# Operand buffers at multiples of 2048 bytes, loads in another order, and work moved between VectorE, GpSimd and ScalarE in a decoder layer

## The diff under test

Small buffers (ident, flag_row, two statistics buffers and a 176-element filler) move from ahead of the feed-forward operands to behind them, so that the operands stand at multiples of 2048 bytes. SyncE's queue issues the x, token and context loads in another order, with two token buffers in place of one, and stores the first weight sums earlier in its queue. The prep and W loads are given max_dma_last_dim=4096 (rows of 4096 bytes); the second prep load waits for the second projection, and W for the first row factors. Each layer's four weight sums are done in two halves at other places of VectorE's order. The second residual sum goes to GpSimd. Output chunk 3 is handled in two parts, parts 2 to 4 are normalized by ScalarE, and the moments of the odd and even chunks have buffers of their own. The factor helper on GpSimd is told its buffers by arguments; that, the semaphores and the declarations are left out here.

```diff
@@ -97,8 +97,9 @@
 OUT_PAIRS = TT // 2
-LAST_PARTS = [(0, 2), (2, 3), (3, 4)]
-STORES = CHUNKS - 1 + len(LAST_PARTS)
+PARTS = [(1, 0, 4), (0, 0, 4), (3, 0, 2), (3, 2, 4), (2, 0, 2), (2, 2, 3), (2, 3, 4)]
+ACT_PARTS = (2, 3, 4)
+STORES = len(PARTS)
 WARM_UP = 2
...
@@ -145,11 +146,7 @@
         a_blk = [sb(f"a_blk{i}", [P, HALF, T], F32R) for i in range(A_SLOTS)]
-        ident = sb("ident", [P, P])
         res2 = sb("res2", [P, TT, D])
-        stats[0:2] = [sb(f"stats{i}", [P, TT, 6]) for i in range(2)]
-        flag_row = sb("flag_row", [1, P])
-        sb("to_next_line", [P, 176])
...
@@ -211,6 +208,13 @@
             U2 = sb("U2", [P, HALF, T])
+            ident = sb("ident", [P, P])
+            flag_row = sb("flag_row", [1, P])
+            stats[0:2] = [sb(f"stats{i}", [P, TT, 6]) for i in range(2)]
+            stats[3] = sb("stats3", [P, TT, 6])
+            mv[3] = sb("mv3", [P, TT, 2])
+            rstd[3] = sb("rstd3", [P, TT])
+            shift[2:4] = [sb(f"shift{i}", [P, TT]) for i in (2, 3)]
             fin = [RT2[:, h * DK:(h + 1) * DK, :].rearrange("p k (t d) -> p (k t) d", d=D) for h in range(2)]
...
@@ -343,37 +347,46 @@
-            load_xT(1)
-            load_ctx(1)
-            for n in range(CHUNKS - 1):
-                if n + 2 < CHUNKS:
-                    load_xT(n + 2)
-                sp.wait_ge(res1_made, 2 * (n + 1))
-                sp.dma_start(xt[:, :, :], x_tok[n + 1]).then_inc(got_xt, 16)
-                if n + 2 < CHUNKS:
-                    load_ctx(n + 2, LAST_KEYS if n + 3 == CHUNKS else T)
-            def keep_x2T(n):
-                sp.wait_ge(x2T_copied, n + 3)
-                sp.dma_start(x2T_d[n], x2T_all[:, n, :, :].rearrange("p k t -> p (k t)")).then_inc(x2T_kept[n], 16)
+            def load_xt(n):
+                if n >= 2:
+                    sp.wait_ge(res1_made, 2 * (n - 1))
+                sp.dma_start(xt[n % 2][:, :, :], x_tok[n]).then_inc(got_xt[n % 2], 16)
...
+            load_xT(1)
+            load_ctx(1)
+            load_xT(2)
+            load_xt(1)
+            load_xT(3)
+            load_xt(2)
+            load_ctx(2)
+            load_xt(3)
+            load_ctx(3, LAST_KEYS)
+            keep_sums(0)
+            def keep_x2T(n):
+                sp.wait_ge(x2T_copied, n + 3)
+                sp.dma_start(x2T_d[n], x2T_all[:, n, :, :].rearrange("p k t -> p (k t)")).then_inc(x2T_kept[n], 16)
             def load_look(i):
...
-            def store(n, made, t0, t1):
-                sp.wait_ge(out_made, made)
+            def store(j):
+                n, t0, t1 = PARTS[j]
+                if j in ACT_PARTS:
+                    sp.wait_ge(act_made, ACT_PARTS.index(j) + 1)
+                else:
+                    sp.wait_ge(out_made, j + 1 - sum(a < j for a in ACT_PARTS))
                 sp.dma_start(out[n, :, t0 * D:t1 * D], fin[n % 2][:, t0:t1, :]).then_inc(stored, 16)
             keep_x2T(0)
-            keep_sums(0)
             keep_sums(1)
...
@@ -432,28 +444,46 @@
...
+            def second_residual(n):
+                pool.wait_ge(x1_made, n + 1)
+                pool.wait_ge(u_copied, n + 1)
+                if n:
+                    pool.wait_ge(x2_made, n)
+                nc.gpsimd.tensor_tensor(res2[:, :, :], res1[n % 2][:, :, :], ub[n % 2][:, :, :], ALU.add).then_inc(res2_made, 1)
...
                     nc.gpsimd.dma_start(prep[layer][:, half, :, :, :].rearrange("p k o t -> p (k o t)"),
-                                        ffn_w[:, c:c + HALF * F]).then_inc(got_prep[layer], 16)
+                                        ffn_w[:, c:c + HALF * F], max_dma_last_dim=4096).then_inc(got_prep[layer], 16)
...
@@ -473,34 +503,38 @@
             load_prep(0)
+            pool.wait_ge(kv_done, 2)
             load_prep(1)
-            nc.gpsimd.dma_start(W[:, :], ffn_w[:, W1:H1]).then_inc(got_W, 16)
-            factors(0, 0, 0)
-            factors(0, 1, 2)
-            factors(1, 0, 4)
-            factors(0, 2, 6)
-            factors(1, 1, 8)
+            first_factors(0, 0)
+            nc.gpsimd.dma_start(W[:, :], ffn_w[:, W1:H1], max_dma_last_dim=4096).then_inc(got_W, 16)
+            second_residual(0)
+            first_factors(1, 2)
             load_block(2)
+            second_factors(0, 4)
+            second_residual(1)
             pool.wait_ge(prep_stored[0], 16)
             load_block(0)
+            first_factors(2, 6)
             load_block(1)
+            second_factors(1, 8)
+            second_residual(2)
             nc.gpsimd.dma_start(W_out[:, :], ffn_w[:, W3:WCOLS]).then_inc(got_W_out, 16)
-            factors(0, 3, 10)
-            factors(1, 2, 12)
-            factors(1, 3, 14)
+            first_factors(3, 10)
+            second_factors(2, 12)
+            second_residual(3)
+            second_factors(3, 14)
             for g in range(A_SLOTS, LAYERS * STEPS):
...
                 if g == 2 * STEPS + A_SLOTS - 1:
-                    factors(2, 0, 16)
-                    factors(2, 1, 17)
-            factors(2, 2, 18)
-            for part, (t0, t1) in enumerate(LAST_PARTS):
-                factors(2, 3 + part, 19 + part, t0, t1)
+                    third_factors(0)
+                    third_factors(1)
+            for j in range(2, STORES):
+                third_factors(j)
             pool.wait_ge(flag_made, 1)
...
...
@@ -628,6 +662,8 @@
                         gated_hi(s, B21, R21, i - 1 - HALF, i - 1)
+                    if s == 0 and i == 14:
+                        act.wait_ge(res2_made, CHUNKS)
                     if i >= 14:
...
@@ -747,6 +783,15 @@
+            for j in ACT_PARTS:
+                n, t0, t1 = PARTS[j]
+                place, f = 2 + n % 2, fin[n % 2]
+                act.wait_ge(norm_ready[2], j + 1)
+                for t in range(t0, t1):
+                    a = nc.scalar.activation(f[:, t, :], f[:, t, :], ACT.Identity, scale=rstd[place][:, t:t + 1],
+                                             bias=shift[place][:, t:t + 1])
+                a.then_inc(act_made, 1)
             act.wait_ge(flag_made, 1)
...
@@ -848,14 +894,6 @@
-            def second_residual(n, first=False):
-                dve.wait_ge(x1_made, n + 1)
-                dve.wait_ge(u_copied, n + 1)
-                if not first:
-                    dve.wait_ge(x2_made, n)
-                nc.vector.tensor_tensor(res2[:, :, :], res1[n % 2][:, :, :], ub[n % 2][:, :, :], ALU.add).then_inc(res2_made, 1)
             def second_moments(n):
...
@@ -865,50 +903,58 @@
                 nc.vector.reciprocal(rden[:, 2 * half:2 * half + 2], y_ps[:, :, D]).then_inc(den_step, 1)
-                dve.wait_ge(got_xt, 16 * (n + 1))
+                dve.wait_ge(got_xt[n % 2], 16 * (n // 2 + 1))
                 dve.wait_ge(den_step, done)
...
                     t = 2 * half + b
-                    s = nc.vector.scalar_tensor_tensor(res1[n % 2][:, t, :], y_ps[:, b, 0:D], rden[:, t:t + 1], xt[:, t, :],
+                    s = nc.vector.scalar_tensor_tensor(res1[n % 2][:, t, :], y_ps[:, b, 0:D], rden[:, t:t + 1], xt[n % 2][:, t, :],
                                                        ALU.mult, ALU.add)
...
                 dve.wait_ge(res1_made, 2 * (n + 1))
+                if n:
+                    dve.wait_ge(norm_ready[0], n)
                 moments(0, n, res1[n % 2])
-            def weight_sums(layer):
+            def weight_sums(layer, second):
...
-                dve.wait_ge(got_prep[layer], 32)
-                nc.vector.tensor_tensor(a22, a21, a22, ALU.add).then_inc(prep_step, 1)
-                nc.vector.tensor_tensor(a21, a11, a21, ALU.subtract).then_inc(prep_step, 1)
-                dve.wait_ge(prep_step, 4 * layer + 1)
-                nc.vector.tensor_tensor(a11, a22, a11, ALU.subtract).then_inc(prep_step, 1)
-                dve.wait_ge(prep_step, 4 * layer + 3)
-                nc.vector.tensor_tensor(a12, a12, a11, ALU.subtract).then_inc(prep_step, 1)
+                if not second:
+                    dve.wait_ge(got_prep[layer], 32)
+                    nc.vector.tensor_tensor(a22, a21, a22, ALU.add).then_inc(prep_step, 1)
+                    nc.vector.tensor_tensor(a21, a11, a21, ALU.subtract).then_inc(prep_step, 1)
+                else:
+                    dve.wait_ge(prep_step, 4 * layer + 1)
+                    nc.vector.tensor_tensor(a11, a22, a11, ALU.subtract).then_inc(prep_step, 1)
+                    dve.wait_ge(prep_step, 4 * layer + 3)
+                    nc.vector.tensor_tensor(a12, a12, a11, ALU.subtract).then_inc(prep_step, 1)
...
                 elu(n + 1)
+                if n == 1:
+                    weight_sums(0, second=True)
+                if n == 2:
+                    weight_sums(1, second=False)
                 first_residual(n, 0)
...
                 cross_biased(n)
-                if n:
-                    second_residual(n - 1, first=n == 1)
                 first_moments(n)
+                if n == 0:
```

(115 more changed lines are left out.)

## The program it belongs to

```python
def linear_attention(x, Wq, Wk, Wv, Wo):
    Q, K, V = elu(x @ Wq.T) + 1, elu(x @ Wk.T) + 1, x @ Wv.T
    num = einsum('bsk,bskm->bsm', Q, cumsum(K[..., :, None] * V[..., None, :], axis=1))
    den = einsum('bsk,bsk->bs', Q, cumsum(K, axis=1))[..., None]
    return num / (den + 1e-6) @ Wo.T

def cross_attention(x, context, Wq, Wkv, Wout, bout):
    ...                     # 16 heads of 64
    mask = j_idx % n_q == i_idx
    attn = softmax(where(mask, sim, max_neg))
    return (attn @ v) @ Wout + bout

def ffn(x):
    h = silu((x @ w1.T) * s1) * ((x @ w2.T) * s2)
    h = gelu((h @ h1.T) * t1)
    h = gelu((h @ h2.T) * t2)
    return (h @ w3.T) * s3

x = layernorm(x + linear_attention(x))
x = layernorm(x + cross_attention(x, ctx))
x = layernorm(x + ffn(x))
```

## Where the time went without the edit

| | |
|---|---|
| median of 3 runs | 402.48 us |
| profiled execution, time / span | 401.55 us / 399.8 us |
| busy over the span: TensorE, VectorE, ScalarE, GpSimd | 365.8, 281.8, 230.5, 53.4 us |
| TensorE busy in 25 to 60 us, granted clock | 28.66 us, 0.95 |
| TensorE busy in 60 to 82 us, granted clock | 12.27 us, 0.77 |
| TensorE busy in 118 to 240 us, granted clock | 121.98 us, 1.00 |
| TensorE busy in 270 to 373 us, granted clock | 103.00 us, 1.00 |
| TensorE busy in 373 to 399.8 us, granted clock | 15.30 us, 0.83 |

### Its profile

The page is one execution under the profiler, slowest core; times in us unless marked ns, Lnnn a source line. Parts: engine busy times, 40 slices in busy tenths (PEclk is TensorE's granted clock), DMA queues, the critical chain, the costliest instruction groups (busy, mean ns, idle before and its releaser), DMA issues.

```text
span 399.8 us, 5009 instructions
## 1 busy us (share of the span) xinstructions
PE 365.8 (91%) x1772; PEld 299.5 (75%) x1772; DVE 281.8 (70%) x563; ACT 230.5 (58%) x411; POOL 53.4 (13%) x89
## 2 busy tenths in 40 slices
PE   7999486389899999999999999999999999999980
PEld 3898375267778788888888997778888888888980
DVE  5246878769698759849586568877949939576674
ACT  3144163447657887677687407647778667777500
POOL 1202050802003010010010011000010010000013
PEclk9999989599999999999999999999999999999995
DMA  7999804795033676667757310403675766751011
GB/s 247 373 220 267 323 0 161 287 362 190 2 125 92 195 219 202 185 189 200 214 156 224 107 52 21 159 1 90 193 215 161 226 180 184 223 160 36 0 54 57
DMA packets 25774, 65.45 MB, mean 164 GB/s; under 512 B 2129, under 2 KB 2834, under 8 KB 24722
## 3 DMA queue, kind: packets, MB, share of 16 engines
q0 software_dynamic: 15648, 36.70, 32.5%
q1 hardware_dynamic: 9026, 26.81, 19.8%
q10 hardware_dynamic: 1072, 1.59, 1.2%
HBM read 52.51 MB, written 8.39 MB: 152 GB/s over the span
## 4 chain that ended last, share of the span: by engine, by line
PE 80%; DVE 6%; DMA 6%; issue 3%; ACT 2%; POOL 1%; SPq 0%; DVEq 0%; ACTq 0%
PE ps L1356 52%; PE ps L1313 12%; PE ps L1375 6%; DMA xT<-in_x_feat 4%; DMA wout<-in_wout 2%; PE ps L1280 2%; PE ps L1222 2%; DVE stats L798 1%; PE ps L1235 1%; PE ps L1181 1%; DVE R L977 1%; PE ps L1185 1%; DVE RT L941 1%; PE ps L1194 1%; PE ps L1244 1%
## 5 line engine op out<-in xcount | busy, mean ns | idle before, releaser
L1356 PE MATMUL ps<-Z_hi,a_blk 128*128 128x512 f32 x448 | 177.6, 396 | 0.0
L1356 PE MATMUL ps<-Z_lo,a_blk 128*128 128x512 f32 x448 | 176.3, 394 | 0.0
L932 DVE TENSOR_TENSOR Z_lo<-R,Z_hi 128x512 fp32r<-128x512 f32 x128 | 80.6, 685 | 52.5 <-ACT Z_hi L601 52.5
L1356 PEld LDWEIGHTS ps<-Z_hi,a_blk 128*128 128x128 f32 x448 | 84.3, 188 | 21.5 <-issue 1.1
L1356 PEld LDWEIGHTS ps<-Z_lo,a_blk 128*128 128x128 f32 x448 | 84.3, 188 | 19.3
L601 ACT CAST Z_hi<-R 128x512 fp32r<-128x512 f32 x128 | 70.3, 620 | 3.6 <-DVE R L977 3.5
L656 ACT ACTIVATE R<-ps,scales 128x512 f32<-128x512 f32 x48 | 31.6, 687 | 19.2 <-PE ps L1356 19.0
L977 DVE SCALAR_TENSOR_TENSOR R<-ps,scales,R 128x512 f32<-128x512 f32 x32 | 23.8, 747 | 14.4 <-ACT R L625 14.4
L625 ACT ACTIVATE R<-ps,scales 128x512 f32<-128x512 f32 x32 | 21.8, 687 | 19.5 <-PE ps L1313 19.5
L1375 PE MATMUL ps<-W_out,Z_hi 128*128 128x256 f32 x128 | 30.6, 282 | 0.0
L1375 PE MATMUL ps<-W_out,Z_lo 128*128 128x256 f32 x128 | 30.6, 282 | 0.0
(11 more groups left out here) (114 smaller groups left out, 462.6 us busy)
## 6 DMA issues: line engine op xcount, KB each, us to landing
a_blk<-weight_sums POOLq DMA_DIRECT2D x16, 1024.0 KB, 5.2
a_blk<-in_ffn_w POOLq DMA_DIRECT2D x12, 1024.0 KB, 5.9
w_orig<-in_ffn_w SPq DMA_DIRECT2D x32, 352.0 KB, 3.1
prep<-in_ffn_w POOLq DMA_DIRECT2D x4, 1024.0 KB, 17.5
weight_sums<-prep SPq DMA_DIRECT2D x2, 2048.0 KB, 9.3
W<-in_ffn_w POOLq DMA_DIRECT2D x1, 2048.0 KB, 30.6
x2T_kept_rows<-x2T_all SPq DMA_DIRECT2D x4, 512.0 KB, 4.0
xT<-in_x_feat SPq DMA_DIRECT2D x3, 512.0 KB, 14.7
```

The costliest lines, as they stand in the source:

```text
L932: nc.vector.tensor_tensor(Z[z][1][:, k, :], raw[:, k, :], Z[z][0][:, k, :].bitcast(F32), ALU.subtract).then_inc(z_ready[z], 1)
L1356: mm = nc.tensor.matmul(ps[:, banks[m], :], a[:, k, m * P:(m + 1) * P], z[part][:, k, :], start=(FRESH[p] and k == 0 and part == 0), stop= ...
```

## Measured

Run time went down by 3.1%.

The changed kernel takes 389.23 us (median of 4 runs, 388.82 to 393.61) against 402.47 us: a ratio of 0.9691, 95% interval 0.962 to 0.9762. Its profiled execution took 389.22 us with a span of 387.5 us, 12.3 us less than the span before.

| piece | before, us | after, us | gained so far |
|---|---|---|---|
| first x transposes (line 1194, now 1237) | 58.52 | 57.12 | 1.4 |
| last context product (1222, now 1265) | 76.41 | 71.94 | 4.5 |
| third gate tile (1313, now 1356) | 86.88 | 83.43 | 3.45 |
| first two hidden layers (1356, now 1399) | 117.36 | 113.56 | 3.8 |
| first outputs (1375, now 1418) | 222.19 | 215.84 | 6.35 |

What follows compares the result with a forecast made beforehand. TensorE never pauses from 118 to 373 us, so gains come only ahead of it, behind it or from shorter matmuls. Sum: 402.5 - 9.5 (head) - 3 (end) = 390 us, range 383 to 396.

Steps and rivals of the forecast that it cites:

- the head: Everything ahead of TensorE's unbroken stretch from 118 us: overlapping gains from x load, mean fill and residual sum, taken as 9.5 us.
- the addresses: Long stretch of 448 matmuls, 233 ns each: nothing in the trace tied this to alignment, counted nothing; 2% would be 5 us.
- the end: Behind the last matmuls: chunk 3's normalization moves to ScalarE, VectorE turns to the last chunk sooner, about 3 us.
- The wait for the x chunk: Head: TensorE's 4.22 us wait for the third x chunk and half clock go; 5 us, less about 1 for weight sums.
- The mean fill behind the weight sums: Head: 9.02 us pause before the last context product shrinks as four weight sums and a residual sum leave; about 5.5 us.
- The residual sum in the gates: Head: the residual sum at 92.89 us on VectorE delayed the second gate operand; removing it gains 1 us.
- The way to a slower time: W, sent near 37 us, lands near 85 us, gates start 4 us late, about 404 us; slower given chance 0.06.

## Looking back

### Why the prediction was right in sum and wrong in its parts

The change makes the kernel 13.2 us faster where 12.5 were forecast (390 us, measured 389.23), but the forecast of 9.5 us at the head, nothing for the addresses and 3 us at the end met 3.8, about 5 and 3.1. Two errors of some 5 us cancelled by luck; the sum is no evidence for its parts.

- **The main cause, which the prediction counted as nothing: where the moving operand of a matmul lies.** The split activations are the moving operand (the 512 columns; the 128 by 128 weights are the stationary one). They stood at 1920 modulo 2048 and now stand at 0. A hidden-layer matmul of fp32r numbers starts 227.2 ns after the one before instead of 232.7; two stretches of 448 gain 2.55 and 2.5 us of the span's 12.3. With the operands alone put back, the changed kernel took 394.92 us and 233 ns a matmul. The step that failed was the argument that output matmuls, with another moving operand, show the same excess over the column rate, and that the addresses therefore have no part. The excess was not the same. Before the change an output matmul (256 columns) took 120.0 ns, 13.3 more than its columns need at 2.4 GHz, and a hidden-layer matmul (512 columns, 213.3 ns) 19.4 more; after it, the hidden-layer matmul has 13.8 left. The output matmuls' moving operand (W_out) did not move, and they take the same time after (15.35 us for 128, 15.36 before), although their stationary operand, the activations, did move. So the excess has two parts, and only one is the address. The Trainium skill's page SBUF — State Buffer, section Operand start alignment, gives only where an operand may start, and says that its runs timed nothing; the runs here show that a legal place can still cost 2.4% of a matmul.
- **The wait for the x chunk: 4 us were counted, about 1 came.** The forecast took away TensorE's wait for a load, with the slower clock behind it, less about 1 us for weight sums that now stand ahead of TensorE's work. The load was sent 9 us sooner (at 22.70 us, not 31.69; the prediction said 20), and the wait did vanish (the projection started at 45.41 us instead of 48.60, at full clock; the old one had run at a granted clock of 0.63, not at half throughout). But TensorE then stood 4.57 us ahead of the transposes, which began only 1.4 us sooner, because they need the moments, GpSimd's factors and ScalarE's normalization of chunk 0. The prediction removed a wait without asking what would end last in its place. The sums cost more than 1 us there: with them back in one later row the projection started at 42.80 us, 2.6 us sooner. With the loads' old order and sending times put back, the kernel took 389.72 us, which the changed kernel's own spread covers, and the wait stayed away, since the load then landed in 13.4 us instead of 16.9. What took the wait away is therefore not the order alone, and the cause stays open.
- **The mean fill behind the weight sums: 5.5 us were counted, 4.5 came, and the sums are only part of them.** The last context product, which needs the mean fill, started 4.5 us sooner (71.94 us against 76.41). With the sums back in one row ahead of the mean fill it started at 73.57 us, so the sums' new places gave 1.6 us of it, net of what they cost earlier. The rest came with the residual sum that left VectorE (1.2 us) and with an earlier start of the work ahead, which no run separates. That kernel took 392.73 us, 3.5 more, but in its profiled run 1.5 of this is a lower clock in the gates. About 1 us of the gain was lost before the gates: ScalarE still had two normalizations to do, of chunk 1, whose factors GpSimd finished at 75.45 us, and of chunk 2, and its first silu table load began at 79.55 us.
- **The residual sum in the gates: 1 us was counted, none came.** It left VectorE, but the third gate tile came 3.45 us sooner and the first hidden layer 3.8. The difference of 0.35 is that of the gate matmuls between them, whose operand moved too (88 of them took 21.04 us before and 20.69 after). VectorE's moments and ScalarE's rounding still stood ahead of the second gate operand: TensorE waited 2.3 us for it (2.1 before).
- **GpSimd's factors beside the sums: not in the forecast, and now on the chain.** A small factor operation that begins while VectorE runs an operation with two operands in SBUF is held until about the end of that one: 2.02 us for 1.04, 1.17 for 0.20. One that began 0.02 us ahead of a weight sum, at 74.12 us, took its usual 1.03. The factors of before met the sums as well (1.99 us at 53.04), but the late projection then hid it. With the sums held until the factors were done, those rows fell to 1.03 and 0.19 us and the transposes began 1.3 us sooner; the kernel took 388.65 us, not to be told from 389.23. The Trainium skill's GPSIMD Engine Reference, section Specifications, says that GpSimd's SBUF interfaces are shared with VectorE, with contention for such operations; the trace agrees. VectorE pays as well: a sum of 128 by 512 that began at 107.00 us, during GpSimd's residual sum, took 1.75 us, and the next one of its line 0.67.
- **The end: the right step and the right size.** Handling output chunk 3 in two parts, with ScalarE normalizing, lets VectorE reach the last chunk at 375.47 us, and the stretch behind the last hidden matmul fell from 26.7 to 23.6 us. With the old end put back that stretch was 26.5 us and the kernel took 392.08 us.
- **The way to a slower time did not open.** The prediction feared that W, the gates' weights, would land late because it is sent later. It landed in 13.0 us instead of 30.6 and was there at about 52 us. Sent at once, with the same rows of 4096 bytes, it took 32.0 us.

### What to carry to other kernels

When a long stretch is back-to-back matmuls of one size, compare the spacing with that of another place of the moving operand before calling it the engine's rate: the price of a filler is a few hundred bytes, and here the gain was 5 us. When a wait is taken away, price the change by the next condition in line, not by the wait; here a wait of 4.2 us went, and the transposes behind it began only 1.4 us sooner. And look whether small operations of GpSimd that stand on the chain begin beside VectorE operations with two operands in SBUF; here that made a 1.04 us operation 2.02, though what it cost the whole kernel was not settled.

### What was not expected of the hardware

The price of an address is even: in the first hidden stretch of before, from 148 us on, the matmuls on high and low parts took 398 and 392 ns in the records by turns, and 389 after, with no slow ones among fast ones. Half of 2048 is enough as a multiple. GpSimd's sum of 128 by 1024 took 2.35 us against VectorE's 1.21.

The same program's executions spread by up to 6 us (384.71 to 390.71 us with the sums held, at mean clocks of 0.990 to 0.972). The profiles show that pauses in the head go with it. Behind a pause of 3.56 us ahead of the transposes TensorE went on at the higher of its two levels (eight transposes in 1.06 us); behind pauses of 3.85 to 5.24 us, in six other kernels, at the lower (1.94 us). This is not a limit between the two lengths: in the same run as the first, a pause of 3.55 us ahead of the last context product was followed by the lower level (eight matmuls in 3.47 us, 1.89 at the higher). Later the same pause of about 2.3 us ahead of the second gate operand was followed by 32 matmuls in 7.55 to 7.60 us in four kernels and in 9.15 and 9.19 us in two (granted clock 1.00 and 0.83). So a pause in the head costs more than its length, and not the same each time.
